# A skip term x times D written by ScalarE ahead of the addition, in the blocks over bands

**Profiler page.** The page is one execution under the profiler, slowest core; times in us unless marked ns, Lnnn a source line. Parts: engine busy times, 40 slices in busy tenths (PEclk is TensorE's granted clock), DMA queues, the critical chain, the costliest instruction groups (busy, mean ns, idle before and its releaser), DMA issues.

```text
span 1085.8 us, 47657 instructions
## 1 busy us (share of the span) xinstructions
PE 955.8 (88%) x20374; PEld 563.1 (52%) x20374; DVE 850.2 (78%) x1362; ACT 780.4 (72%) x1520; POOL 350.1 (32%) x391
## 2 busy tenths in 40 slices
PE   4899888899888988898899989998899989799995
PEld 2455545555454544554555545554555545458862
DVE  5689787888977887888889878987698877775464
ACT  3788787887778877878878788887789876433331
POOL 8611131131221401311313223113123123575375
PEclk9899999999999999999999999999999999899997
DMA  3403101100111101011001011011011002256631
GB/s 76 152 16 101 33 16 36 42 17 15 23 35 34 38 3 33 17 36 43 17 15 32 25 34 38 3 35 34 17 42 37 15 15 81 62 144 171 155 76 40
DMA packets 111754, 50.36 MB, mean 46 GB/s; under 512 B 85752, under 2 KB 104504, under 8 KB 111544
## 3 DMA queue, kind: packets, MB, share of 16 engines
q1 hardware_dynamic: 98072, 41.54, 14.8%
q0 software_dynamic: 3072, 3.15, 1.1%
q10 hardware_dynamic: 10400, 2.62, 1.1%
HBM read 24.66 MB, written 10.49 MB: 32 GB/s over the span
## 4 chain that ended last, share of the span: by engine, by line
PE 50%; issue 17%; ACT 14%; DVE 12%; POOL 4%; DMA 1%; SPq 0%; ACTq 0%; DVEq 0%; POOLq 0%
PE ybank L1121 9%; PE ring L1026 8%; PE ring L1101 4%; PE ring L1060 4%; ACT em L1493 3%; PE oss L1136 3%; PE ring L1046 3%; DVE em L1939 3%; PE ring L978 2%; PE ring L1037 2%; PE oss L1139 2%; POOL xs L656 2%; DVE yt L1946 2%; POOL zs L656 2%; ACT gs L1575 2%
## 5 line engine op out<-in xcount | busy, mean ns | idle before, releaser
L1939 DVE TENSOR_TENSOR em<-em,gs 128x1536 f32<-128x1536 f32 (+1 forms) x192 | 300.3, 1583 | 11.5 <-ACT em L1493 10.7
L1493 ACT ACTIVATE em<-ring 128x512 f32<-128x512 f32 x480 | 248.8, 598 | 25.2 <-PE ring L1101 20.9
L1121 PE MATMUL ybank<-em,xdt 64*32 64x64 f32 (+1 forms) x12288 | 180.1, 237 | 26.5 <-issue 25.3
L1121 PEld LDWEIGHTS ybank<-em,xdt 64*32 64x32 f32 x12288 | 150.5, 105 | 88.1 <-issue 60.4
L597 POOL TENSOR_TENSOR ysq<-yg 128x512 f32<-128x512 f32 x72 | 84.5, 1173 | 279.3 <-DVE yg L1959 279.3
L1101 PE MATMUL ring<-rt,lt 128*64 128x512 bf16 x960 | 145.6, 392 | 20.2 <-ACT em L1493 11.7
L1967 DVE TENSOR_TENSOR on<-oss,rr 128x256 f32<-128x256 f32 x96 | 40.4, 421 | 79.3 <-ACT rr L1510 74.4
L604 POOL TENSOR_TENSOR x_t<-on,x_b 128x256 f32<-128x256 f32 x48 | 41.7, 869 | 182.1 <-DVE on L1967 182.1
L1946 DVE SCALAR_TENSOR_TENSOR yt<-xs,col,ybank 128x256 f32<-128x256 f32 x192 | 83.1, 474 | 21.2 <-PE ybank L1121 21.1
L1101 PEld LDWEIGHTS ring<-rt,lt 128*64 128x64 bf16 x960 | 44.4, 109 | 105.3 <-issue 41.3
L604 POOL TENSOR_TENSOR x_b<-on,x_b 128x256 f32<-128x256 f32 x48 | 35.0, 730 | 194.4 <-DVE on L1967 194.4
(11 more groups left out here) (311 smaller groups left out, 1816.2 us busy)
## 6 DMA issues: line engine op xcount, KB each, us to landing
x_b<-x_t SPq DMA_DIRECT2D x48, 128.0 KB
rt<-wcat SPq DMA_DIRECT2D x64, 96.0 KB, 2.1
cm<-bc SPq DMA_DIRECT2D x24, 224.0 KB, 2.6
rt<-lt SPq DMA_DIRECT2D x120, 24.0 KB
sorted_y<-yt ACTq DMA_DIRECT2D x10, 256.0 KB
sorted_x<-h_b SPq DMA_DIRECT2D x4, 512.0 KB, 4.4
cw<-in_L_conv_t_cw SPq DMA_DIRECT2D x6, 320.0 KB
cw<-in_L_conv_b_cw SPq DMA_DIRECT2D x6, 320.0 KB, 3.3
```

Source lines behind the costliest of these rows:

```text
L1121: mm = pe.matmul(ybank[QUAD * q:QUAD * (q + 1), ab, to:to + hi - lo], xdt[m % 2][rows, 8 * (i % 2) + 4 * first + q, r, :], em[rows, p % EM ...
L1493: emptied(act.activation(em[:, p % EM_SLOTS, :, HALF * j:HALF * (j + 1)], o.rearrange("p (h t) -> p h t", h=HEADS), ACT.Exp), "seg", n, i, ...
L1939: dve.tensor_tensor(e, e, gs[n % 2][:, i:i + 1, 0:wide].to_broadcast([P, HEADS, wide]), ALU.mult).then_inc(s_w, 1)
```

**Old kernel.**

| what | value |
|---|---|
| median of 3 runs | 1090.97 us (1089.29 to 1095.66) |
| span of the profiled execution | 1085.8 us |
| TensorE matmul busy | 955.8 us (88%) |
| VectorE busy | 850.2 us (78%) |
| ScalarE busy | 780.4 us (72%) |
| GpSimd busy | 350.1 us (32%) |
| chain that ended last | PE 50%, issue 17%, ACT 14%, DVE 12% |

**Task.**

```python
def mamba2(x, ...):                       # once over time, once over bands, per layer
    z, xBC, dt = split(x @ Win)
    xs, B, C = split(silu(conv(xBC)))
    dt = softplus(dt + dt_bias)
    dA = exp(dt * -exp(A_log))
    xh = xs.reshape(b, l, HEADS, P); xdt = xh * dt[..., None]
    # h = dA * h + xdt (x) B ;  y = h . C   along the sequence
    y = scan(step, h0, (dA, xdt, B, C)) + D[None, None, :, None] * xh
    return rmsnorm(y.reshape(b, l, DIN) * silu(z), gnorm) @ Wout
```

**Modification.** In blocks over bands, ScalarE writes `xs` times D into `yt` at four places in its list of a block. VectorE waits for that write, then adds both halves of `ybank` in one instruction of 512 elements, in place, instead of two instructions of 256. Blocks over time stay as they were.

```diff
+            def scale_skip(k, c):
+                if kind(k) == 0:
+                    return
+                if 4 * k + c >= 2:
+                    act.wait_ge(s_yg, 4 * k + c - 1)
+                act.wait_ge(s_xs, 4 * k + 2 * (c // 2) + 2)
+                act.activation(yt[c % 2][:], xs[k % 2][:, 4 * T * c:4 * T * (c + 1)], ACT.Copy,
+                               scale=col[pass_of(k) % 2][:, D_COL:D_COL + 1]).then_inc(s_xd, 1)
...
                 exps(k, 2)
+                scale_skip(k, 0)
                 exps(k, 3)
                 if more:
                     square_x(n, 1)
+                scale_skip(k, 1)
                 exps(k, 4)
...
                 if more:
                     softplus(n)
+                scale_skip(k, 2)
                 exps(k, 7)
                 inverse_root(k, 0)
...
                     exp_a(pass_of(k) + 1)
+                scale_skip(k, 3)
                 inverse_root(k, 2)
                 if more:
                     copy_gram(n)
...
             def add_skip(k, c):
                 m = 4 * k + c
+                if kind(k) == 1:
+                    dve.wait_ge(s_xd, skips(k) + c + 1)
+                    dve.wait_ge(s_y, 2 * m + 2)
+                    v = yt[c % 2][:].rearrange("p (v a w) -> p a v w", a=2, w=HALF)
+                    dve.tensor_tensor(v, v, ybank[:, :, 0:2 * T].rearrange("p a (v w) -> p a v w", w=HALF), ALU.add
+                                      ).then_inc(s_yf, 1)
+                    return
                 dve.wait_ge(s_y, 2 * m + 2)
```

More of the change, by code:

```diff
@@ L365, in build @@
         s_ysq1 = sem("second_couple_squared")
+        s_xd = sem("skip_scaled")
         s_m0 = sem("first_mix_turned")
@@ L461, in rt_count, with skips @@
             return 16 * sum(rt_dmas(m) for m in range(n + 1))
+        def skips(k):
+            return 4 * sum(kind(m) for m in range(k))
         block = ctx.enter_context(nc.Block())
@@ L1707, in _ @@
             exps(LAST, 2)
+            scale_skip(LAST, 0)
             exps(LAST, 3)
+            scale_skip(LAST, 1)
             exps(LAST, 4)
@@ L1711, in _ @@
             exps(LAST, 5)
+            scale_skip(LAST, 2)
             inverse_root(LAST, 0)
@@ L1717, in _ @@
             inverse_root(LAST, 1)
+            scale_skip(LAST, 3)
             early_square(1)
```

**After the run.** Change in run time: +0.52%.

| what | before | after |
|---|---|---|
| median of 9 runs each | 1090.97 us (1089.29 to 1096.87) | 1098.12 us (1095.82 to 1102.03) |
| ratio after / before | | 1.0052, 95% interval 1.0030 to 1.0073 |
| span of the profiled execution | 1085.8 us | 1095.8 us |
| VectorE busy | 850.2 us | 843.4 us |
| ScalarE busy | 780.4 us | 806.0 us |

The ratio is taken over all the runs and is not the quotient of the two medians, which lie 7.2 us apart; it is worth 5.7 us on 1090.97 (3.3 to 8.0). The two profiled spans differ by 10.0 us; each is one execution, and that of before lies at the low end of its runs, so the traces are read here for where the time goes, and the ratio for how much.

A forecast was written before the change was run, and what follows sets the result against it. TensorE is busiest, but three engines hand each other the chain in a block, so changes count only where their engine ends the wait: 1091 - 2 (VectorE) + 3 (first two writes) + 3.3 (fourth), about 1095 us, range 1087 to 1103.

The forecast's parts named there:

- The length of the new addition: VectorE, band blocks: one addition of 512 elements, 0.683 us by the nearest row, replaces a pair of about 0.87 us.
- That the fourth write lies on the chain where a time block follows: ScalarE, before the inverse root after the table load: six times 0.55 us, 3.3 us of loss in full.
- That the third write costs nothing: ScalarE, band blocks: the third write falls into small idles and costs nothing.
- That the fourth write hides in the first band block of a pair: ScalarE, first band block of a pair: the fourth write stands ahead of an idle of 0.83 us and hides.
- That the first two writes hide in the first block: ScalarE, first band block of a pair: 1.1 us of writes hide ahead of an exponential idling 1.72 us for TensorE.
- The term of half a microsecond in every second block, 3 us: ScalarE, second band blocks: first two writes meet only 0.24 and 0.85 us of idle; 0.5 us six times.
- The credit of 2 us for VectorE: VectorE, band blocks: of 9 us of work saved by 48 shorter additions, 2 us credited, as it carries some 12% of the chain.
- VectorE's 9 us of saved work are paid in full: Strongest other side: shorter additions start the gating earlier in all 48 couples, only fourth writes cost; about 1085 us; faster 0.14.
- The long addition does not cost anything by itself: Rival for VectorE's half alone: the long addition holds the bank or delays the gate; 1091 us or more, no chance given.
- That ScalarE's load as such counts: Rival for the moved fourth write: ScalarE's load counts wherever the writes stand; ratio 1.005, no chance given.

**Why the prediction came near, and which of its steps missed.**

The change makes the kernel 0.52% slower (0.30 to 0.73%), 5.7 us, and the main cause is three of the four writes that ScalarE now makes in each block over bands, one for each couple of sequence pairs. The first two hold up the second norm root of the next block, an inverse root of ScalarE that VectorE's `h` (that block's input times the root) and then TensorE's projections wait for. The fourth holds up the inverse root behind the second table load, near the end of the block. With the first two couples added as before, without a write, and the fourth write moved behind the earlier table load, the kernel is level with before (ratio 1.0004, 0.9985 to 1.0024). The first two writes by themselves, with the old additions, make it 8.0 us slower (6.2 to 9.6).

The forecast, 1095 us, had the direction and, nearly, the size; the time, 1098.12 us, lies in its range. It summed 2 us of gain on VectorE, 3 us of loss from the first two writes and 3.3 us from the fourth. Point by point:

- **The length of the new addition** was put at 0.683 us by a neighbour of the same size; it is 0.680. The write was put at 0.61 us; it takes 0.72, and starts the next instruction 0.61 us later, so 0.06 us more than the 0.55 that was used.
- **That the fourth write lies on the chain where a time block follows**: it does, and the root came 0.63 us later there. With that write moved, the kernel took 1.0026 (1.0004 to 1.0048) of the time of before instead of 1.0052 (1.0030 to 1.0073). These intervals overlap; that the stretch up to this root went back to its old length, 11.65 us instead of 12.27, is the firmer sign.
- **That the third write costs nothing** fits: the kernel that is level with before still has it.
- **That the fourth write hides in the first band block of a pair** (of two that follow each other; behind the second a block over time comes), ahead of an idle of 0.83 us, failed. The root came about 0.6 us later in both blocks of a pair (11.77 to 12.37 and 11.65 to 12.27 us from the root before it), and the next norm root did not come correspondingly sooner after it (3.45 and 3.38 us in first blocks).
- **That the first two writes hide in the first block** held in the first three of these blocks and failed in the last three. The idle of 1.72 us that was to hide them came from a pause of TensorE. TensorE in two of the first three, kernel before; the second is the block of that idle:

```profile
276.34 0.34 PE L1121 MATMUL ybank<-em,xdt 64*32 64x64 f32 x14 [1.82 <-issue]
...
424.95 0.54 PE L1121 MATMUL ybank<-em,xdt 64*32 64x64 f32 x34 [2.05 <-issue]
```

- The pause of 2.05 us, and what follows it up to the norm root (stretch, its length, busy us of TensorE's matmuls and weight loads, VectorE, ScalarE and GpSimd, then TensorE's granted clock, DMA share, GB/s):

```profile
422.90:424.95 2.05, 0.00 (x1) 0.00 (x1) 1.71 (x2) 1.34 (x3) 0.63 (x1) 1.00 0.52 120
424.95:429.08 4.13, 4.13 (x46) 1.87 (x48) 2.61 (x4) 1.09 (x3) 0.84 (x1) 0.59 0.13 27
```

- The granted clock was 1.00 in the pause and fell behind it, to a mean of 0.59, so it is not what made the idle; in the block at 272 us the clock stayed at 1.00, and ScalarE's same exponential idled 1.56 us. The first three first blocks have such a pause before and after the change, and there the time up to the norm root did not grow (5.84 to 5.85 us, 6.57 to 6.29, 8.26 to 6.14, the 8.26 with the fallen clock). The last three have none. ScalarE in one of them, before:

```profile
573.41 0.63 ACT L1452 ACTIVATE xsq<-x_b 128x512 f32<-128x512 f32 x1
573.95 1.06 ACT L1493 ACTIVATE em<-ring 128x512 f32<-128x512 f32 x2
575.46 0.69 ACT L1458 ACTIVATE rstd<-ring,eps 128x512 f32<-128x512 f32 x1 [0.45 <-PE ring L978]
```

- Here the exponential follows without idle, only 0.45 us is there for 1.2 us of writes, and the norm root came 0.46 to 0.73 us later in these three blocks.
- **The term of half a microsecond in every second block, 3 us**, was mis-sized by this and by a second step: it counted an idle of 0.85 us that stands behind the norm root as room for the two writes. That idle is 0.98 us after the change and took up nothing, while the norm root ahead of it came 0.74 us late. Besides, VectorE's `h` instruction behind the norm root fell into GpSimd's square and took 1.06 us instead of 0.68 in one block, and 0.37 to 0.44 us longer in all of the last six of eleven blocks. With the two writes taken out of the change, both were as before in these six. The two writes alone cost 8.0 us.
- **The credit of 2 us for VectorE**: its shorter additions alone gain 2.8 us (0.4 to 5.2), so the size was right by itself. All four writes with the old additions lose 13.6 us (8.9 to 18.4), and with the new ones 5.7, so in their company the shorter additions look worth some 8 us. That this is more than they gain alone is not clear of noise: worked out from the two intervals it is, as an estimate, 2.6 to 13.2 us. One part is seen: with the writes and the old additions, `h_t` took 1.22 us in later blocks, with the new ones 1.05, as GpSimd's square then starts sooner and is sooner out of the way. What makes up the rest was not isolated.

So that the sum came near is in part luck. ScalarE's side cost 13.6 us (8.9 to 18.4) where 6.3 was forecast, and VectorE's side gave back more than the 2 us credited, by these numbers some 8 (2.6 to 13.2); the two errors are of opposite sign.

Of the other ways to explain the time, that VectorE's 9 us of saved work are paid in full without the writes falls (2.8 us alone, 0.4 to 5.2). The long addition does not cost anything by itself, and no instruction of VectorE waits for a write, so the hand-over isn't the cause either. That ScalarE's load as such counts is unlikely: the kernel that is level with before keeps half of the writes, and its loss is 0.4 us (1.6 us faster to 2.6 slower), where half of the loss would be 2.8. No run put the first two writes in another place, so that their place and not their number costs is argued from the trace.

**What to carry to other kernels.**

When work moves to an engine that is idle a quarter of the time, look in its list for what stands behind each new instruction, and read the idle time there in several repetitions of the stage, not in one: here a pause of another engine made 1.72 us of idle in one repetition, and three of six repetitions had no such pause. Ask too whether an idle stands ahead of the result that the others wait for; idle behind it, 0.85 us here, takes up no delay. Put such a write where the engine waits for another one anyway, as behind the earlier table load here, and keep it from a place ahead of the next stage's first step. A term that is small by itself, as the shorter addition was (2.8 us), may be worth more once another delay has brought its engine onto the chain; the runs here suggest it and do not settle it.

**What the runs showed of the hardware.**

VectorE and GpSimd hold each other up, and the order decides who pays. In one band block, VectorE's `h_t` (the product of a block's input and its norm root) began 0.15 us ahead of GpSimd's square in the kernel before: 0.68 us for `h_t`, 1.42 for the square. With ScalarE's writes it began 0.53 us behind it: 1.06 us for `h_t`, 1.04 for the square, and `h_t` ended 0.55 us after the square did. The Trainium skill, page "SBUF — State Buffer", section "Who interferes with whom", says that a VectorE instruction with two SBUF inputs contends with a GpSimd instruction that reads SBUF, and that "Issue order, not op shape, decides who blocks"; the trace agrees, with 0.38 us more for whichever of the two came second.

TensorE's list holds pauses for which the profile names no wait, and they set how much a delay of ScalarE costs. In the kernel before, TensorE stood still for 1.16, 1.82 and 2.05 us in the opening stretch of the first three first band blocks, at places where it stood still in the kernel after too (1.17, 1.55 and 1.50 us); in the last three no such pause stands there. In the middle of the gram (the products whose copies `gs` ScalarE makes behind the second table load) of one block it stood still for 0.58 us in the kernel before, 0.85 with the whole change and 1.13 with the fourth write moved. From the inverse root there to the next norm root it took 3.83, 3.48 and 4.45 us, against 3.46, 3.44 and 3.53 in other such blocks of the same kernels: with the whole change, where ScalarE's root comes 0.6 us later, the pause costs next to nothing. What makes these pauses stays open.
